# Two norms applied inside the exponential instead of to the rows, in a transformer block on one Trainium2 chip

**Profiler page.** How to read it: one execution, slowest core, us unless ns; L and a number is a source line. 1 busy time by engine, 2 the same in 40 slices (tenths; PEclk the granted TensorE clock), 3 DMA queues, 4 the chain that set the end, 5 groups by cost and what they waited for, 6 DMA issues and landing times.

```text
span 78.1 us, 1902 instructions; the slowest of 8 cores (77.1 to 78.1 us)
## 1 busy us (share of the span) xinstructions
PE 67.1 (86%) x679; PEld 51.4 (66%) x684; DVE 53.1 (68%) x161; ACT 40.9 (52%) x125; POOL 31.6 (40%) x55
## 2 busy tenths in 40 slices
PE   4998997678889876999999998998999999999700
PEld 4997775375567633857868645964487779989600
DVE  4836279496799957429896371667896898757820
ACT  4921794786001046895277596942546478538000
POOL 5987892002999999400001100205022243352310
PEclk9999999999999999999999999999999999999998
DMA  0898260047000730000000000000000000001120
GB/s 17 294 193 237 50 184 0 0 173 242 4 0 4 265 138 8 8 0 0 13 0 0 4 0 8 0 0 0 0 0 0 0 8 0 0 0 34 34 68 3
DMA packets 3481, 3.89 MB, mean 50 GB/s; under 512 B 464, under 2 KB 2832, under 8 KB 3472
## 3 DMA queue, kind: packets, MB, share of 16 engines
q1 hardware_dynamic: 3328, 3.64, 15.4%
q10 hardware_dynamic: 144, 0.13, 0.5%
HBM read 1.90 MB, written 0.26 MB: 28 GB/s over the span
## 4 chain that ended last, share of the span: by engine, by line
PE 46%; DVE 21%; ACT 9%; POOL 8%; issue 6%; DMA 3%; POOLq 1%; another core or an unknown queue 1%; DVEq 0%
DVE a_nmax L671 12%; PE bank_d L935 3%; PE bank_a L807 3%; DMA strips<-nmaxT 3%; PE bank_c L962 3%; PE bank_c L1057 3%; PE bank_b L807 3%; PE bank_d L807 3%; ACT probs L517 3%; PE bank_b L1009 2%; PE bank_a L1043 2%; POOL q_rstd L403 2%; PE bank_a L824 2%; PE bank_a L854 2%; ACT W_abs L478 2%
## 5 line engine op out<-in xcount | busy, mean ns | idle before, releaser
L432 POOL TENSOR_TENSOR p_rstd<-p_mv,power 128x1 f32<-128x1 f32 x4 | 2.2, 558 | 20.9 <-DVE p_mv L710 20.9
L814 PE MATMUL bank_d<-ones 128*128 128x128 f32 x30 | 5.9, 389 | 1.0 <-DVE ones L590 1.0
L422 POOL TENSOR_SCALAR W_neg<-W_sb,W_nthr 128x512 f32<-128x512 f32 x2 | 4.0, 1996 | 6.8 <-DVE W_nthr L602 6.8
L814 PEld LDWEIGHTS bank_d<-ones 128*128 128x128 f32 x30 | 5.8, 300 | 1.0 <-DVE ones L590 1.0
L517 ACT ACTIVATE probs<-bank_d 128x512 f32<-128x512 f32 x9 | 5.4, 612 | 1.4 <-PE bank_a L935 1.1
L671 DVE TENSOR_REDUCE a_nmax<-bank_a 128x2 f32<-128x512 f32 (+1 forms) x7 | 4.7, 684 | 1.4 <-PE bank_a L916 1.4
L442 POOL TENSOR_TENSOR z_rstd<-z_mv,power 128x1 f32<-128x1 f32 x4 | 2.2, 548 | 6.6 <-DVE z_mv L756 6.6
L935 PE MATMUL bank_d<-strips 32*128 32x128 f32 x36 | 4.2, 285 | 0.6 <-DMA strips<-nmaxT 0.6
L671 DVE TENSOR_REDUCE a_nmax<-bank_b 128x4 f32<-128x512 f32 (+1 forms) x6 | 4.1, 682 | 0.6 <-remote 0.6
L935 PEld LDWEIGHTS bank_d<-strips 32*128 32x128 f32 x36 | 3.2, 185 | 1.7 <-DMA strips<-nmaxT 1.1
L671 DVE TENSOR_REDUCE a_nmax<-bank_d 128x2 f32<-128x512 f32 (+1 forms) x6 | 4.1, 680 | 0.0
(11 more groups left out here) (259 smaller groups left out, 228.4 us busy)
## 6 DMA issues: line engine op xcount, KB each, us to landing
strips<-kq_parts SPq DMA_DIRECT2D x6, 256.0 KB, 2.6
W_sb<-in_W SPq DMA_DIRECT2D x1, 512.0 KB, 5.0
pfV_sb<-in_pfV SPq DMA_DIRECT2D x1, 320.0 KB, 2.9
pfKT_sb<-in_pfKT SPq DMA_DIRECT2D x1, 256.0 KB, 5.8
out<-x_out SPq DMA_DIRECT2D x4, 64.0 KB, 1.7
KT_sb<-in_KT SPq DMA_DIRECT2D x1, 192.0 KB, 5.5
V_sb<-in_V SPq DMA_DIRECT2D x1, 192.0 KB, 5.7
x_in<-in_x ACTq DMA_DIRECT2D x1, 128.0 KB, 2.7
```

What stands on the lines that cost most here:

```text
L422: nc.gpsimd.tensor_scalar(W_neg[:, i, :], W_sb[:, i, :], W_nthr[:, i:i + 1], 1.0, ALU.is_lt, ALU.mult)\
L814: mm(A.d[:, 0:P], ones[:], ones[:], start=True, stop=True)
```

**Starting point.**

| what | value |
|---|---|
| median of 3 runs | 80.26 us |
| the profiled execution's own time, its span | 79.86 us, 78.1 us |
| spans of the 8 cores | 77.1 to 78.1 us |
| TensorE busy (products of ones included) | 67.1 us, 86% |
| VectorE busy | 53.1 us, 68% |
| ScalarE busy | 40.9 us, 52% |
| GpSimd busy | 31.6 us, 40% |
| chain that ended last, by engine | TensorE 46%, VectorE 21%, ScalarE 9%, GpSimd 8%, issue 6%, DMA 3% |
| largest line of that chain | a_nmax (L671) 12% |

**Computes.**

```python
def pattention(x, K, V):
    a = softmax(128**-0.5 * x @ K.T)
    return a @ V

def attn_block(x):                       # x already normalised once
    h = layer_norm(x)
    k, q, v = pattention(h, kK, kV), pattention(h, qK, qV), pattention(h, vK, vV)
    o = causal_sdpa(heads(q), heads(k), heads(v))
    x = pattention(o, pK, pV) + x
    return pattention(layer_norm(x), fK, fV) + x      # the mixture

x = x + layer_norm(attn_block(layer_norm(x)))
x = x + layer_norm(ffn(layer_norm(x)))                # ternary weights W1, W2, relu
```

**Modification.** The opening's rows are centred only (h_ln is x minus its mean), and the reciprocal root goes into the exponentials of q, k and v as their scale; the negated row maximum is multiplied by it first (q_bias). For the mixture, the keys are centred once, by a product with the identity less 1/128, so y1 itself is transposed; the norm's reciprocal root is the exponential's scale there too (m_bias), and proj_ln with f_ln is gone. The keys take one product of 512 columns and one copy. All engines' lists and the table of banks are put in a new order, WARM goes from 15 to 10, and the load of W goes behind KT, V and pfKT.

```diff
+            def make_centring():                                   # GpSimd
+                pool.wait_ge(*pool_prep.at("ident"))
+                nc.gpsimd.tensor_scalar(centring[:], ident[:], 1.0, -1.0 / C, ALU.mult, ALU.add)\
+                    .then_inc(*pool_keys.done("centring"))
...
+            def centre_keys():                                     # ScalarE
+                act.wait_ge(*pe_keys.at("centred"))
+                copy(fKT_centred[:], bank_of(A, "keys")[:]).then_inc(*act_keys.done("centred"))
...
             def qkv_exp(s, t, name):
-                act.wait_ge(*s.dve_nmax.at(f"max{t}"))
+                act.wait_ge(*s.dve_bias.at(f"bias{t}"))
...
-                                     bias=s.q_nmax[:, t, i:i + 1], accum_out=s.q_sum[:, t, i:i + 1])\
+                                     bias=s.q_bias[:, t, i:i + 1], scale=s.q_rstd[:, 1, t:t + 1],
+                                     accum_out=s.q_sum[:, t, i:i + 1])\
...
             def mix_exp(s, t):
-                act.wait_ge(*s.dve_tail[t].at("mix_max"))
-                nc.scalar.activation(s.m_exp[:, t, :], tail_bank(s, t, "mix_logits")[:], ACT.Exp, bias=s.m_nmax[:, t:t + 1],
+                act.wait_ge(*s.dve_tail[t].at("mix_bias"))
+                nc.scalar.activation(s.m_exp[:, t, :], tail_bank(s, t, "mix_logits")[:], ACT.Exp,
+                                     bias=s.m_bias[:, t:t + 1], scale=s.p_rstd[:, t:t + 1], accum_out=s.m_sum[:, t:t + 1])
...
             def qkv_ln(s):                                         # VectorE
                 dve.wait_ge(*pool_prep.at("eps1"))
-                dve.wait_ge(*s.pool_ln.at("rstd"))
                 for t in range(NT):
-                    normalise(s.h_ln[:, t, :], s.x_in[:, t, :], s.q_mv, s.q_rstd[:, 1, :], t)\
-                        .then_inc(*s.dve_ln.done(f"ln{t}"))
+                    dve.wait_ge(*s.dve_ln.at(f"mv{t}"))
+                    centre(s.h_ln[:, t, :], s.x_in[:, t, :], s.q_mv, t).then_inc(*s.dve_ln.done(f"ln{t}"))
+            def qkv_bias(s, t):
+                dve.wait_ge(*s.pool_ln.at("rstd"))
+                dve.wait_ge(*s.dve_nmax.at(f"max{t}"))
+                nc.vector.tensor_scalar(s.q_bias[:, t, :], s.q_nmax[:, t, :], s.q_rstd[:, 1, t:t + 1], None, ALU.mult)\
+                  .then_inc(*s.dve_bias.done(f"bias{t}"))
...
-            def proj_ln(s, t):
-                dve.wait_ge(*s.pool_tail[t].at("rstd"))
-                normalise(s.f_ln[:, t, :], s.y1[:, t, :], s.p_mv, s.p_rstd, t).then_inc(*s.dve_tail[t].done("ln"))
+            def mix_bias(s, t):
+                dve.wait_ge(*s.pool_tail[t].at("rstd"))
+                dve.wait_ge(*s.dve_tail[t].at("mix_max"))
+                nc.vector.tensor_scalar(s.m_bias[:, t:t + 1], s.m_nmax[:, t:t + 1], s.p_rstd[:, t:t + 1], None, ALU.mult)\
+                  .then_inc(*s.dve_tail[t].done("mix_bias"))
...
+            def centre_keys():                                     # TensorE
+                pe.wait_ge(f_loaded, 16)
+                pe.wait_ge(*pool_keys.at("centring"))
+                await_bank(A, "keys")
+                mm(bank_of(A, "keys")[:], centring[:], pfKT_sb[:, NP:NP + NF], start=True, stop=True)\
+                    .then_inc(*pe_keys.done("centred"))
...
             def mix_ln_T(s, t):
-                pe.wait_ge(*s.dve_tail[t].at("ln"))
+                pe.wait_ge(*s.dve_tail[t].at("y"))
-                transposes(tail_bank(s, t, "ln_T"), [s.f_ln[:, t, :]]).then_inc(*s.pe_tail[t].done("ln_T"))
+                transposes(tail_bank(s, t, "ln_T"), [s.y1[:, t, :]]).then_inc(*s.pe_tail[t].done("ln_T"))
             def mix_logits(s, t):
+                pe.wait_ge(*act_keys.at("centred"))
-                mm(tail_bank(s, t, "mix_logits")[:], s.fT[:, tile(t)], pfKT_sb[:, NP:NP + NF], start=True, stop=True)\
+                mm(tail_bank(s, t, "mix_logits")[:], s.fT[:, tile(t)], fKT_centred[:], start=True, stop=True)\
...
             # VectorE's list, its beginning
-                (make_ones,), (clear_strips, A), (qkv_stats, A), (qkv_stats, B), (qkv_ln, A), (qkv_ln, B),
-                (qkv_max, A, 0), (qkv_max, A, 1), (qk_rsum, A, 0), (qk_prob, A, 0, 'k'), (qk_prob, A, 0, 'q'),
+                (make_ones,), (qkv_stats, B), (qkv_stats, A), (qkv_ln, A), (qkv_ln, B), (clear_strips, A),
+                (qkv_max, A, 0), (qkv_bias, A, 0), (qkv_max, A, 1), (qkv_bias, A, 1), (qkv_max, B, 0), (qk_rsum, A, 0),
...
             # GpSimd's list
-                (qkv_rstd, A), (qkv_rstd, B), (x1_rstd, B), (x1_rstd, A), (keep_x1, A, 0), (clear_v, A), (clear_v, B),
-                (quantize, 0), (quantize, 1), (keep_x1, A, 1), (keep_x1, B, 0), (keep_x1, B, 1), (proj_rstd, A, 0),
-                (proj_rstd, A, 1), (proj_rstd, B, 0), (mix_rstd, A, 0), (z_rstd, A, 0), (proj_rstd, B, 1),
+                (qkv_rstd, A), (qkv_rstd, B), (clear_v, A), (clear_v, B), (make_centring,), (quantize, 0), (x1_rstd, B),
+                (x1_rstd, A), (keep_x1, A, 0), (keep_x1, A, 1), (proj_rstd, A, 0), (keep_x1, B, 0), (keep_x1, B, 1),
+                (quantize, 1), (proj_rstd, A, 1), (mix_rstd, A, 0), (proj_rstd, B, 0), (proj_rstd, B, 1),
...
```

More of the change, by code:

```diff
@@ L94, in build_block @@
         pfV_sb = sb("pfV_sb", [P, 1 + KC, C])
+        centring = sb("centring", [C, C])
+        fKT_centred = sb("fKT_centred", [C, NF])
         W_sb = sb("W_sb", [P, 2, FF])
@@ L104, in build_block @@
         b2_sb = sb("b2_sb", [P, C])
-        K_loaded, V_loaded, p_loaded, pf_loaded, W_loaded, b_loaded = (
-            sem(f"{n}_loaded") for n in ("K", "V", "p", "pf", "W", "b"))
+        K_loaded, V_loaded, p_loaded, f_loaded, pf_loaded, W_loaded, b_loaded = (
+            sem(f"{n}_loaded") for n in ("K", "V", "p", "f", "pf", "W", "b"))
         pool_prep = Track(sem("pool_prep"), ["zero_ident", "ident", "power", "no_count0", "eps0", "no_count1", "eps1", "zero_ident_bf", "ident_bf", "zero_row",
@@ L115, in build_block @@
         pe_prep = Track(sem("pe_prep"), ["sums"])
+        pool_keys = Track(sem("pool_keys"), ["centring"])
+        pe_keys = Track(sem("pe_keys"), ["centred"])
+        act_keys = Track(sem("act_keys"), ["centred"])
         ALL = (0, 1, 2, 3)
@@ L144, in sequence @@
             s.q_nmax = own("q_nmax", [P, NT, 3])
+            s.q_bias = own("q_bias", [P, NT, 3])
             s.q_sum = own("q_sum", [P, NT, 3])
@@ L177, in sequence @@
             s.p_rstd = own("p_rstd", [P, NT])
-            s.f_ln = own("f_ln", [P, NT, C])
             s.fT = own("fT", [C, T])
             s.m_nmax = own("m_nmax", [P, NT])
+            s.m_bias = own("m_bias", [P, NT])
             s.m_sum = own("m_sum", [P, NT])
@@ L211, in sequence @@
             s.dve_nmax = track("dve_nmax", ["max0", "max1"])
+            s.dve_bias = track("dve_bias", ["bias0", "bias1"])
             s.dve_rsum = track("dve_rsum", ["rsum0", "rsum1"])
@@ L232, in sequence @@
             s.pe_tail = [track(f"pe_tail{t}_", [*TAIL_STEPS]) for t in range(NT)]
-            s.dve_tail = [track(f"dve_tail{t}_", ["o_rsum", "o", "max", "rsum", "prob_T", "y", "stats", "mv", "ln",
-                                                  "mix_max", "mix_rsum", "mix_y", "mix_stats", "mix_mv", "mix_centre",
+            s.dve_tail = [track(f"dve_tail{t}_", ["o_rsum", "o", "max", "rsum", "prob_T", "y", "stats", "mv",
+                                                  "mix_max", "mix_bias", "mix_rsum", "mix_y", "mix_stats", "mix_mv", "mix_centre",
                                                   "x2", "z_stats", "z_mv", "z", "u_stats", "u_mv", "u_centre", "out"])
@@ L255, in build_block @@
[L255 to L264, removed]
@@ L270, in build_block @@
-                (B, "down:1", (7,)), (A, "fill0", (5,))]
+                (A, "fill2", (1,)), (A, "fill1", (0,)), (A, "fill6", (1,)), (A, "fill3", (3,)),
+                (A, "row0", (0, 1, 2, 3)), (A, "row1", (5, 6, 4, 7)), (A, "keys", (0,)), (A, "max_T0", (1,)),
+                (A, "fill7", (2,)), (A, "sums", (3,)), (A, "row2", (5, 1, 2, 0)), (A, "fill5", (6,)),
+                (A, "col0", (4, 7, 6, 5)), (A, "max_T1", (1,)), (B, "row0", (2, 4, 0, 3)), (B, "row1", (7, 6, 5, 1)),
+                (A, "fill0", (2,)), (A, "col1", (4, 0, 2, 3)), (A, "out0", (7,)), (A, "col2", (6, 4, 0, 5)),
@@ new lines, in build_block @@
+                (A, "att_T:0", (2,)), (B, "row2", (1, 3, 7, 6)), (A, "o_T:0", (4,)), (B, "max_T0", (2,)),
+                (A, "out1", (0,)), (B, "max_T1", (5,)), (A, "logits:0", (1,)), (B, "col0", (4, 2, 3, 7)),
+                (A, "prob_T:0", (6,)), (A, "att_T:1", (0,)), (B, "col1", (5, 1, 4, 6)), (A, "o_T:1", (2,)),
+                (A, "out:0", (0,)), (B, "out0", (3,)), (A, "logits:1", (7,)), (A, "ln_T:0", (2,)),
+                (B, "col2", (5, 0, 1, 4)), (A, "prob_T:1", (6,)), (B, "att_T:0", (7,)), (A, "mix_logits:0", (3,)),
@@ new lines, in build_block @@
+                (A, "out:1", (2,)), (B, "o_T:0", (5,)), (B, "out1", (6,)), (A, "ln_T:1", (0,)), (B, "logits:0", (7,)),
```

(91 more changed lines are left out.)

57 lines of the change are left out of this document (5 added, 52 removed).

**Effect.** The kernel now needs 5.4% less time.

The changed kernel takes 75.84 us (median, 75.62 to 75.95) against 80.21 us in the same comparison: a ratio of 0.946, 95% interval 0.943 to 0.949. The profiled execution took 75.76 us, its span is 74.0 us.

A forecast was written before the change was run, and what follows sets the result against it. The prediction held that no one engine bounds the kernel, but a chain through GpSimd's power at the opening and TensorE's fixed order in the tails. Sum: 80.26 - 1.2 (opening) - 1.1 (tails) = 78.0 us, range 76.4 to 79.7.

The forecast's parts named there:

- the tails' term: Tails, from y to the transposes: power, f_ln and statistics leave the way, put at 1.1 us of the end.
- 1.6 us of latency per tile: Tails: 0.59 us power, 0.35 us f_ln and about 0.6 us statistics removed, less 0.3 us for the bias.
- only a new order can harvest the latency: Last tile's transpose at 59.83: TensorE runs the mixture's output until 59.78, so only reordering gains there; products of ones can go.
- The opening's 1.2 us: Opening: centring skips VectorE's 1.43 us wait for the power; 1.2 us gained and carried through to A's twelve maxima.
- The first row maximum, forecast near 7.7: Opening, VectorE: centrings end near 5.8, two strip clears of 0.91 us follow, maximum starts near 7.7 instead of 9.20.
- The product for the bias: Opening: the product with the reciprocal root adds about 0.3 us with its handover.
- The keys' centring: A 512-column product and a copy, falling into the attention maxima where VectorE is slower; costs nothing.
- The prediction's strongest way to the other side: GpSimd's late quantisation delays the second tile's power, exponential and feed-forward by 2 us: 80.5 us, or 82 if both halves do.

**Why the prediction had the direction right and the size wrong.**

The forecast was 2.3 us, 1.2 from the opening and 1.1 from the tails; the change gave 4.4 us. By the traces, the last output tile is computed 3.0 us earlier (71.62 for 74.64), and the wait for the last store behind it is 1.1 us shorter (1.2 for 2.3), which nothing in the forecast stood for and whose cause is open. The main cause of the 3.0 us is a pair that works only together. The new lists bring B's attention and projection ahead of A's mixture, and the mixture's new arithmetic (centred keys, the reciprocal root in the exponential) lets TensorE transpose the residual y1 at once, instead of standing until the power and the normalisation are done. These kernels show it, each beside the kernel before, 79.9 to 80.2 us with its last output tile at 74.64:

- Both changes of the arithmetic in the old order: 80.12 us, last output tile at 74.81 (read from an execution of 79.23 us).
- The new lists from B's row products on, old arithmetic, old opening: 80.56 us and 75.22. TensorE waited four times, 3.4 us, for the normalised rows.
- The same lists with the mixture's arithmetic: 76.67 us and 72.50. TensorE didn't wait for those rows at all.
- All of the change: 75.84 us and 71.62. All of it but the mixture's arithmetic: 79.05 us and 74.86.

The step that failed is the tails' term, "I put this at 1.1 us of the end". It was reckoned as what could be kept of 1.6 us of latency per tile, from power, normalisation and statistics, and measured 2.1 us of work (74.64 to 72.50 with the late lists and the mixture's arithmetic). Where the rest of the new order is in place, leaving the arithmetic out costs 3.2 us (74.86 for 71.62). In the old order hardly any of that latency could be had, since the transposes stood late enough in TensorE's list that only weight loads waited, 0.5 us. Even at the first tile, where power and normalisation stood on the chain that ended last, the transpose came only 0.3 us earlier without them (43.40 for 43.67), behind other products. In the new order the latency would have been on the path. Nor did the last tile's way get shorter: from its y1 to its mixture exponential it took 4.56 us before (57.85 to 62.41) and 4.64 us after (54.39 to 59.03). In the kernel after, VectorE's list fills that stretch. The gain is that this y1 comes 3.5 us earlier, a matter of what stands between the tiles. (Within the new order the arithmetic did shorten this way a little: without it, it took 5.08 us, from 56.98 to 62.06.) The prediction did say that only a new order can harvest the latency, but then sized the harvest by the one tile, and not by what the order does to the other sequence. The sum also had no term for the wait behind the last store's issue.

The opening's 1.2 us also missed, in the other direction. Centring did begin without the power, but A's first attention maximum came only 0.2 us earlier on the slowest core (20.53 for 20.71), and 0.2 to 0.9 us earlier from core to core. Rows of the two traces tell why. The first row maximum, forecast near 7.7, started at 8.30 (before: 9.20). The first statistics start at 4.09 instead of 3.30: the rows landed 3.1 to 3.3 us after their issue instead of 2.6 to 2.7, and B's are now taken first. The product for the bias, put at 0.3 us with its handover, took 0.83 us, so that the exponential starts 1.46 us behind the maximum's start instead of 0.63. And each exponential of 128 columns grew from 0.35 to 0.46 us with the reciprocal root as its scale. The Trainium skill, "ScalarE: Activation LUTs", section "What ACT_TABLE_LOAD costs", states about 93 ns for each per-partition operand of an activation; the trace agrees, with about 0.1 us.

The long bias product is a wait for GpSimd: it was issued at 8.90 while GpSimd's clearing of 1024 columns ran from 8.75 for 0.95 us, and it ended at 9.73, 0.03 us after it. The same product took 0.23 us where GpSimd was idle. With both changes of the arithmetic in the old order and the products of ones between the tails left out, two of these products took 1.22 and 0.93 us on one core, and each ended 0.02 to 0.03 us after a clearing of GpSimd's. The Trainium skill, "SBUF — State Buffer", section "SBUF: two separate sides", describes a port pair that VectorE and GpSimd share, locked for a whole instruction. The trace agrees in when the wait ends; that it is this port no run shows. The clearing had been GpSimd's later work before the change, and the new list put it there.

Together the opening, the load order, A's first lists and the later quantisation are worth 0.8 us of time (76.67 to 75.84) and 0.9 us at the last output tile (72.50 to 71.62); which of them, no run tells. In the full new order without the mixture's arithmetic the old opening costs more: with it the kernel took 82.29 us instead of 79.05, 2.2 us of it at the last output tile and 1.1 in the wait for the last store. There, with 10 warming products and the rows as late as before, the granted clock of TensorE was 0.50 to 0.54 between 8.6 and 12 us on one core, and low on four others too, where it was 1.00 on all cores with centred rows. How much of the 2.2 us is the clock and how much the late rows, no run tells.

The keys' centring was forecast to cost nothing. It is covered by the same runs: with it and the old order the time didn't move. The prediction's strongest way to the other side was the late quantisation in front of A's second power, holding that tile back. It did happen in part (the power of that tile ran at 50.90 with its input ready at 48.65) but held nothing, as the row maximum that its result is multiplied with was only done at 52.02.

A theory of ours fell on the way as well: that B's row products, brought ahead of A's column products, carry the gain. That move alone ended B's maxima 1.6 us earlier and made the kernel slower, 81.55 us; within the pair it was not tried by itself.

**What to carry to other kernels.**

Where engines run fixed lists, a shorter dependency and a new order can each be worth nothing and both together 2 to 3 us: before pricing a removed latency, look at whether the engine behind it waits there now, and if not, ask what could be moved ahead if that wait could never arise. A chain that saves nothing in the old order is no proof that it is worthless, and an order that loses with the old arithmetic isn't either. Follow one instant late in the kernel (here the last tile's residual) through both traces; it says at once whether the time was gained ahead of it or behind it.

**What the runs showed of the hardware.**

The wait for the last store differed between kernels, for the same store of 64 KB. SyncE's wait for it was 2.3 us in the kernel before:

```profile
SPq L354 <- DMA out<-x_out: 2.3, 1, 2.3
```

and 1.2 us in the kernel after:

```profile
SPq L361 <- DMA out<-x_out: 1.2, 1, 1.2
```

Over all ten traces its length goes with the arithmetic. In the five kernels that have none of the new arithmetic it was 1.6 to 2.6 us on every core, and in the five that have some of it, only the opening's or only the mixture's included, it was 1.2 to 1.3 us on every core. So a quarter of the measured gain, 1.1 of 4.4 us, lies behind the last work of the engines. Of the 3.9 us between the two kernels with the late order 2.7 are work (72.50 and 75.22 at the last x_out). What sets the wait is open; no run isolated it.

A second step, of about 1 us, lies in the opening of the kernels with the new arithmetic in the old order. With the arithmetic alone the cores' spans are 76.6 to 77.3 us or 78.0 to 78.3, with nothing between; its trace has the short kind only. In the trace of the same kernel without the four pairs of products of ones both kinds occur, and there the wait for the last store is 1.2 to 1.3 us in both. What differs is the first maximum of A: 20.4 to 20.9 us on four cores, 21.7 to 21.9 on the other four. On these four A's first bias product was issued at 9.83 to 10.10, shortly before GpSimd's two clearings of 1024 columns (10.0 to 12.1) or as they began, and both bias products of A took 0.93 to 1.22 us. On the short cores it was issued at 8.91 to 9.56 and took 0.23 to 0.35 us. A wait for GpSimd thus shows in these rows as a longer duration of the instruction, and not as idle time before it.
